# Values of an attention layer in a stage of their own, by seven block products, with output in units of four heads

### What is the reference?

```python
q = h @ Wq + bq; k = h @ Wk + bk; v = h @ Wv + bv        # 512 -> 4096 (32 heads of 128)
q, k = rms_norm(q, gq), rms_norm(k, gk)                  # over all 4096
attn = softmax(einsum('bhqd,bhkd->bhqk', q, k) / sqrt(128))
x = x + (einsum('bhqk,bhkd->bhqd', attn, v) per head, joined) @ Wo + bo
x = x + ffn(conv(x))                                     # grouped convolution, int8 matmul
```

### Which lines change?

Values get a stage of their own between queries and keys and the output. For eight heads at a time, seven block products (each of four groups, six matmuls a group) fill two sets of four PSUM banks in turn; ScalarE and VectorE split their weights, GpSimd makes the sums of weights, and VectorE adds the products together. The four blocks that result are stored to memory and read back in the output stage, a tile of four heads and four groups at a time. The totals of the norm and the first softmax are made within this stage. The output stage has 64 units in each half, of four heads and one group: the attention sum goes to VectorE (bias), ScalarE (high part) and GpSimd (low part). A softmax covers four heads and four groups. Scores are made for two heads at once, and one of the four sums of squares goes from GpSimd to VectorE. In the second half, the tail's first four groups are loaded before the output stage.

```diff
+SETS = HEADS // 4
+OCTS = HEADS // 8
+VW = KT // 2 * VN
+VKS = TERMS * OCTS
...
+                def octet(c):
+                    sp.dma_start(rawv[c % 2][:].rearrange("p a n -> p (a n)"), wv[c]).then_inc(s_rv[c % 2], 16)
+
+                def stored(c, j, tile, at):
+                    sp.dma_start(vd[at[0], at[1]], tile[:].rearrange("p g n -> p (g n)")).then_inc(s_vst[j], 16)
+
+                if h:
+                    sp.wait_ge(s_x1, 16 * h)
+                octet(0)
+                sp.wait_ge(s_wlo, 2 * (h + 1) * HEADS)
+                octet(1)
+                for c in range(OCTS):
+                    if 1 <= c < OCTS - 1:
+                        sp.wait_ge(s_vlo, h * VKS + TERMS * c)
+                        sp.wait_ge(s_vcomb, h * 4 * OCTS + 4 * c)
+                        octet(c + 1)
+                    if c == OCTS - 1:
+                        sp.wait_ge(s_vlo, h * VKS + TERMS * c)
+                        sp.dma_start(yacc[:], xr[h]).then_inc(s_xa, 16)
+                    for j, (idx, tile, at) in enumerate(((3, v22, (2 * c + 1, 1)), (4, vp1, (2 * c, 0)),
+                                                         (5, vu2, (2 * c, 1)), (6, vu3, (2 * c + 1, 0)))):
+                        sp.wait_ge(*vdrained(h, TERMS * c + idx, CG - 1))
+                        stored(c, j, tile, at)
+                        if c == OCTS - 1 and j == 0:
+                            sp.wait_ge(s_vp, h * VKS * CG + CG * (VKS - 3))
+                            sp.dma_start(wor[:], wo[0]).then_inc(s_wr, 16)
+                            sp.wait_ge(s_vst[1], 16 * OCTS * h + 16)
+                            sp.dma_start(vin[0][:].rearrange("p g n -> p (g n)"), vd[0, 0]).then_inc(s_vin[0], 16)
+                if h + 1 == HALVES:
+                    sp.wait_ge(s_fin, 1)
+                    sp.wait_ge(s_x1, 16)
+                    for s in range(SL):
+                        load(s, s)
+                        rows_in(s, s)
+                for j in range(4):
+                    sp.wait_ge(s_vst[j], 16 * OCTS * (h + 1))
+                sp.dma_start(vin[1][:].rearrange("p g n -> p (g n)"), vd[0, 1]).then_inc(s_vin[1], 16)
...
+                pool.wait_ge(s_vp, h * VKS * CG + CG * (VKS - 3))
+                nc.gpsimd.memset(pt[0][:], 0.0).then_inc(s_ptz, 1)
+
+                pool.wait_ge(s_wohi, h * SETS + 1)
+                ptt(wol[0][:], wor[:], rnd(woh[0][:]), ALU.subtract).then_inc(s_wolo, 1)
+                pool.wait_ge(s_vp, (h + 1) * VKS * CG)
+                pool.wait_ge(s_vst[2], 16 * OCTS * (h + 1))
+                pool.wait_ge(s_vst[3], 16 * OCTS * (h + 1))
+                nc.gpsimd.memset(pt[1][:], 0.0).then_inc(s_ptz, 1)
+                if h + 1 == HALVES:
+                    for s in range(SL):
+                        nc.gpsimd.memset(xim[s][:, :, 0:PAD], 0.0)
+                        last = nc.gpsimd.memset(xim[s][:, :, DM + PAD - TPAR + 1:XW], 0.0)
+                    last.then_inc(s_fin, 1)
+
+                def step(i, k):
+                    if live(i, k):
+                        pool.wait_ge(s_oh, TURN * i + (h * UNITS + k + 1))
+                        if k >= 2:
+                            pool.wait_ge(s_y, TURN * i + (h * UNITS + k - 1))
+                        ptt(ol[k % 2][:], ov[k % 2][:], rnd(oh[k % 2][:]), ALU.subtract).then_inc(s_ol, 1)
+                    if k % HG == 5 and live(i, k + HG):
+                        m = k // HG + 1
+                        pool.wait_ge(s_wohi, 2 * i + (h * SETS + m + 1))
+                        ptt(wol[m % 2][:], wor[:], rnd(woh[m % 2][:]), ALU.subtract).then_inc(s_wolo, 1)
...
+            def scores(h, j, bank, first):
+
+                pe.wait_ge(s_k0, 2 * j + (h * HEADS + 2))
+                pe.wait_ge(s_k1, 2 * j + (h * HEADS + 2))
+                pe.wait_ge(s_qt, 4 * j + (2 * h * HEADS + 4))
                 if not first:
-                    pe.wait_ge(s_sev, n + h * HEADS)
...
+                for s in range(2):
+                    for g in range(HG):
+                        for q in range(QUADS):
+                            r = slice(g * P + 32 * q, g * P + 32 * q + 32)
+                            at = slice((s * HG + g) * SEQ, (s * HG + g + 1) * SEQ)
+                            last = mm(ps[32 * q:32 * q + 32, bank, at], qk[0][s][:, r],
+                                      qk[1][s][:, r], start=True, stop=True, tile_position=(0, 32 * q))
...
+                def vproduct(k):
+
+                    product = ORDER[k % TERMS]
+                    blk = {P1: b11, P2: b21, P3: b22, P4: t4, P5: t1, P6: t2, P7: t3}[product]
+                    pe.wait_ge(s_vlo, h * VKS + k + 1)
+                    for g in range(CG):
+                        if k == 0 and g == 0:
+                            pe.wait_ge(s_k1, (h + 1) * HEADS)
+                        elif k == 0 and g == CG - 1:
+                            pe.wait_ge(s_sev, (h + 1) * PAIRS - 1)
+                        elif k == 1 and g == CG - 1:
+                            pe.wait_ge(s_sev, (h + 1) * PAIRS)
+                        elif k == VTOT + 1:
+                            pe.wait_ge(s_mean, 3 * h + 1)
+                        elif k == VTOT:
+                            pe.wait_ge(*vdrained(h, k - 1, g))
+                        elif k >= 2:
+                            pe.wait_ge(*vdrained(h, k - 2, g))
+                        for kt in range(KT // 2):
+                            w = slice(kt * VN, (kt + 1) * VN)
+                            for j, (a, b) in enumerate(((0, wsh), (1, wsh), (0, wsl))):
+                                last = mm(ps[:, vbank(k, g), :], blk[a][:, kt, g * P:(g + 1) * P],
+                                          b[k % 2][:, w], start=kt == 0 and j == 0, stop=kt == 1 and j == 2)
+                        last.then_inc(s_vp, 1)
+
...
+                for k in range(VKS):
+                    if k == VTOT:
+                        totals()
+                    vproduct(k)
+                    if k == 0:
+                        scores(h, PAIRS - 1, BANK[P4], False)
...
+                        n = k // CG
+                        if k % CG == 0:
+                            pe.wait_ge(s_vin[n % 2], 32 * i + (h * 16 * SETS + 16 * (n // 2) + 16))
+                            pe.wait_ge(s_pt, CT * i + (h * SOFTS + n + 1))
+                        if k >= 2:
+                            pe.wait_ge(s_o, TURN * i + (h * UNITS + k - 1))
+                        elif isinstance(i, int) and k == 0:
+                            pe.wait_ge(*vdrained(h, VKS - 1, CG - 1))
...
+                        for hh in range(4):
+                            last = mm(ps[:, OB[k % 2], hh * P:(hh + 1) * P],
+                                      vin[n % 2][:, k % CG, hh * HD:(hh + 1) * HD], pt[n % 2][:, hh, k % CG, :],
                                       start=True, stop=True)
                         last.then_inc(s_pv, 1)
...
+                    u = k - OLEAD
                     if live(i, u):
+                        m = u // HG
+                        if u % HG == 0:
+                            pe.wait_ge(s_wolo, 2 * i + (h * SETS + m + 1))
+                        pe.wait_ge(s_ol, TURN * i + (h * UNITS + u + 1))
                         if u >= 2:
+                            pe.wait_ge(s_ya, TURN * i + (h * UNITS + u - 1))
+                        for hh in range(4):
+                            w = slice(hh * DM, (hh + 1) * DM)
                             for j, (a, b) in enumerate(((oh, woh), (ol, woh), (oh, wol))):
+                                last = mm(ps[:, YB[u % 2], :], a[u % 2][:, hh, :], b[m % 2][:, w],
+                                          start=hh == 0 and j == 0, stop=hh == 3 and j == 2)
                         last.then_inc(s_y, 1)
...
+                def vhigh(k):
+
+                    c, product = k // TERMS, ORDER[k % TERMS]
+                    if product in (P1, P2, P4):
+                        act.wait_ge(s_rv[c % 2], 16 * (OCTS // 2 * h + c // 2 + 1))
+                    else:
+                        act.wait_ge(s_vcomb, h * 4 * OCTS + 4 * c + {P5: 1, P6: 2, P7: 3, P3: 4}[product])
+                    if k == 0:
+                        act.wait_ge(s_proj, h * PRODS + TERMS * (HEADS - 1))
+                    elif k == 1:
+                        act.wait_ge(s_proj, (h + 1) * PRODS)
+                    else:
+                        act.wait_ge(s_vp, h * VKS * CG + CG * (k - 1))
+                    fn(wsh[k % 2][:, 0:VW], vsource(k), ACT.Copy).then_inc(s_vhi, 1)
...
+                def vlow(k):
+
+                    dve.wait_ge(s_vhi, h * VKS + k + 1)
+                    tt(wsl[k % 2][:, 0:VW], vsource(k), rnd(wsh[k % 2][:, 0:VW]), ALU.subtract).then_inc(s_vlo, 1)
...
+                def post(k, g):
+
+                    product, bank = ORDER[k % TERMS], ps[:, vbank(k, g), :]
+                    c = k // TERMS
+                    dve.wait_ge(s_vp, h * VKS * CG + CG * k + g + 1)
```

(223 more changed lines are left out.)

652 lines of the change are left out of this document (288 added, 364 removed).

### What does the profiler show before the change?

The page is one execution under the profiler, slowest core; times in us unless marked ns, Lnnn a source line. Parts: engine busy times, 40 slices in busy tenths (PEclk is TensorE's granted clock), DMA queues, the critical chain, the costliest instruction groups (busy, mean ns, idle before and its releaser), DMA issues.

```text
span 1729.6 us, 33218 instructions
## 1 busy us (share of the span) xinstructions
PE 1619.7 (94%) x11596; PEld 1290.1 (75%) x11596; DVE 1179.9 (68%) x1981; ACT 676.9 (39%) x1316; POOL 920.2 (53%) x679
## 2 busy tenths in 40 slices
PE   4999999986999999999799999998799999999865
PEld 3788887875888888878678888886688888888521
DVE  6766677757666666676677777666776666666576
ACT  4555555542322322223555555553222232322311
POOL 3788888875333234312298888887244333232012
PEclk9999999997999999999999999999899999999998
DMA  2111111122110011102211111112111110110798
GB/s 103 50 49 49 49 49 49 49 84 75 37 49 29 32 49 49 36 13 74 73 49 49 49 49 52 57 49 98 37 49 49 36 49 25 36 49 1 198 233 220
DMA packets 39281, 107.08 MB, mean 62 GB/s; under 512 B 3776, under 2 KB 3904, under 8 KB 39232
## 3 DMA queue, kind: packets, MB, share of 16 engines
q1 hardware_dynamic: 38800, 105.39, 20.5%
q10 hardware_dynamic: 432, 1.05, 0.2%
HBM read 98.04 MB, written 8.39 MB: 62 GB/s over the span
## 4 chain that ended last, share of the span: by engine, by line
PE 83%; DVE 6%; DMA 3%; issue 2%; POOL 2%; SPq 2%; ACT 1%; DVEq 0%; POOLq 0%; ACTq 0%
PE ps L551 34%; PE ps L717 20%; PE ps L686 19%; PE ps L701 6%; DMA xim<-x_scratch 2%; PE ps L572 2%; SPq L359 1%; DVE yacc L1163 1%; POOL acc L448 1%; DVE sc L1021 1%; PE ps L650 1%; DMA raw<-wvo 1%; DVE pt L1153 0%; POOL pt L488 0%; SPq L367 0%
## 5 line engine op out<-in xcount | busy, mean ns | idle before, releaser
L448 POOL TENSOR_TENSOR acc<-acc,sq 128x512 f32<-128x512 f32 x248 | 361.5, 1479 | 78.5 <-ACT sq L819 78.3
L686 PE MATMUL ps<-wv,hTh 128*128 128x512 f32 x1024 | 364.8, 400 | 9.8 <-POOL wv L425 9.8
L897 ACT ACTIVATE oh<-ps,bvp 128x128 fp32r<-128x128 f32 x512 | 159.6, 363 | 507.6 <-PE ps L701 507.5
L422 POOL TENSOR_TENSOR woh<-raw,ones 128x1024 fp32r<-128x1024 f32 x32 | 62.1, 1941 | 512.7 <-PE ps L717 511.0
L1173 DVE SCALAR_TENSOR_TENSOR ol<-ps,cst,oh 128x128 fp32r<-128x128 f32 x512 | 155.9, 346 | 233.3 <-ACT oh L897 232.2
L717 PE MATMUL ps<-woh,oh 128*128 128x512 f32 x512 | 224.8, 439 | 25.3 <-DVE ol L1173 25.3
L686 PEld LDWEIGHTS ps<-wv,hTh 128*128 128x128 f32 x1024 | 195.7, 191 | 55.0 <-POOL wv L425 9.9
L551 PE MATMUL ps<-tTh,wsh 128*128 128x512 f32 x512 | 202.0, 395 | 8.1 <-DVE tTl L1026 5.6
L686 PE MATMUL ps<-wv,hTl 128*128 128x512 f32 x512 | 204.3, 399 | 0.0
L717 PE MATMUL ps<-wol,oh 128*128 128x512 f32 x512 | 203.5, 397 | 0.0
L551 PE MATMUL ps<-tTh,wsl 128*128 128x512 f32 x512 | 201.2, 393 | 0.0
(11 more groups left out here) (130 smaller groups left out, 2842.3 us busy)
## 6 DMA issues: line engine op xcount, KB each, us to landing
raw<-wqk SPq DMA_DIRECT2D x64, 512.0 KB, 3.5
raw<-wvo SPq DMA_DIRECT2D x64, 512.0 KB, 3.5
xim<-x_scratch SPq DMA_DIRECT2D x64, 256.0 KB, 14.8
sc<-x SPq DMA_DIRECT2D x2, 2048.0 KB, 10.1
yacc<-x SPq DMA_DIRECT2D x2, 2048.0 KB, 9.0
xg<-x_scratch SPq DMA_DIRECT2D x16, 256.0 KB, 14.6
out<-zo SPq DMA_DIRECT2D x16, 256.0 KB, 13.7
x_scratch<-yacc SPq DMA_DIRECT2D x1, 2048.0 KB, 7.4
```

Source lines behind the costliest of these rows:

```text
L422: nc.gpsimd.tensor_tensor(hi, raw[s][:, 0:PIECE], ones[:, 0:1].to_broadcast([P, PIECE]), ALU.mult).then_inc(s_cut, 1)
L448: nc.gpsimd.tensor_tensor(a, a, sq[m][:], ALU.add).then_inc(s_acc, 1)
L686: last = mm(ps[:, VB[n % 4], :], a[:, kt, g * P:(g + 1) * P], wv[four % 2][:, b, c], start=kt == 0 and j == 0, stop=kt == KT - 1 and j == 2)
L897: last = fn(oh[u % 2][:, hh, :], ps[:, O0 + u % 2, hh * P:(hh + 1) * P], ACT.Identity, bias=bvp[s][:, hh:hh + 1])
```

### How long did it take before?

| what | us |
|---|---|
| time, median of 3 (lowest, highest) | 1733.5 (1730.56, 1734.59) |
| the profiled execution's own time, its span | 1731.55, 1729.6 |
| TensorE, VectorE, ScalarE, GpSimd busy in it | 1619.7, 1179.9, 676.9, 920.2 |
| first half: the last query and key product ends, the last output product ends | 380.1, 826.5 |
| VectorE's instructions of one softmax (one pair of heads, 512 columns), 430 to 820 | 7.7 |
| TensorE idle for the tail's inputs from memory | 25.5 |

### What did the forecast say?

TensorE was taken to bound the attention part before and the query and key stage still. Sum: 1733.5 - 45.6 (matmuls) - 38 (overlap) + 18 (stall) - 9 (tail) + 8 (VectorE's delays) = 1667 us, range 1632 to 1700.

### Did it help?

Change in run time: +1.6%.

| | median us | runs | ratio to before, 95% interval |
|---|---|---|---|
| before | 1732.15 | 1730.56 to 1734.59 | |
| after | 1759.88 | 1758.86 to 1760.80 | 1.0159 [1.0141, 1.0176] |

The account below looks back on a forecast made before the run.

Parts of the forecast that it names:

- the query and key stage stays bound by TensorE: Stage of queries and keys: claimed that TensorE still limits it after the change; no time was added or taken off.
- the saving of matmuls: Values, each half: 672 matmuls instead of 768, 96 x 0.2375 us saved, 22.8 us a half, 45.6 in all.
- the stages that overlap: Between stages: value products cover the totals and the softmax where TensorE waited; 19 us gained per half, 38 in all.
- VectorE's delays: Output stage: VectorE gets close to its limit, 13.2 us against TensorE's 14.3 for four units; 8 us added.
- Filling the output pipeline: Start of the output stage, behind the last store of values: remains as idle time, about 16 us with what else is left.
- the stall by the tail's loads: Second half: 5 MB in twenty issues queue ahead of the second tile of values, over 20 us; 18 us stall added.
- The tail gained: Tail: the four groups' loads made earlier take about 9 us off it.
- VectorE keeps up with the output stage: Output stage: four units cost VectorE 13.2 us, one 7.7 us softmax included, against TensorE's 14.3.
- The strongest way to slower: Output stage: GpSimd's new work stretches softmax, sums and evictions to 4.5 us a unit; adds 119 us, about 1786; slower 0.06.

### Why was the prediction wrong?

The main cause: one small part of the change, the fourth sum of squares moved from GpSimd to VectorE, slowed the stage of queries and keys from 346.9 to 381.6 and 386.6 us in the two halves. With that addition alone given back to GpSimd, and all the rest of the change kept, the kernel took 1659.4 us instead of 1759.9, and the stage 338.5 and 335.3 us. With the addition alone put into the kernel before, it took 1776.6 us instead of 1733.1.

- **The step that failed: "the query and key stage stays bound by TensorE".** The prediction gave this stage no term; it measured +74.4 us. Before, TensorE was busy there throughout (310.00 of 310 us from 60 to 370), but a circle of VectorE and ScalarE ran beside it with only 0.57 us to spare in each 10.56 us head: VectorE makes the second query row, ScalarE squares and scales it and then copies the first product of the next head, and VectorE can't go on without this copy. The addition was put inside this circle. A head then took 11.25 us where it had no scores, and TensorE was busy for 283.77 of the 310 us. VectorE's share of busy time, 75% in this stage after the change, shows nothing of it: with the same addition put where VectorE waited for ScalarE anyway, the kernel took 1666.0 us, though VectorE was then busy 87% of the stage.
- **The addition was also longer than its shape suggests.** A 128x512 addition of VectorE with an operand from PSUM takes 0.69 us here; this one, with both operands from SBUF, took 0.68 at best, 1.34 in the median and up to 1.80. In the timelines it ends about 0.55 us after GpSimd's addition that runs beside it: GpSimd's 1.30 us addition began at 202.69 and VectorE's at 202.75, which lasted 1.79. In the head where VectorE's began first (at 87.62, GpSimd's at 87.86), VectorE's took 0.68 and GpSimd's 1.60. The Trainium skill ("SBUF — State Buffer", section "SBUF: two separate sides") says that a VectorE instruction with two SBUF inputs and a GpSimd instruction that reads SBUF take a shared port pair as an exclusive lock, so that whichever starts second is blocked for the whole instruction of the other; these rows agree with it. At 0.68 us the addition would have overrun the 0.57 us of slack by 0.11 us a head, 7 us over 64 heads: an estimate from these figures, which no run tried. By it most of the loss comes from the lengthening of an instruction in that place. The trace of before held a warning: from 430 to 820 us the softmax's multiplication from SBUF took 1645 ns in the mean and its subtraction of the same shape 684; at 448.35 and 474.22 GpSimd was splitting weights beside the multiplication, at 464.24 it was idle beside the subtraction.
- **The joint scores made it worse, but are not the cause.** The changed kernel makes the scores for two heads at once. They stand two products into the next head and wait for ScalarE's scaled queries, which the addition made late: TensorE waited 30 times, 61.8 us in all, and the granted clock from 60 to 370 us fell from 1.00 to 0.96. Put one product later, the scores no longer stalled it so, and the kernel took 1719.2 us. With the addition given back to GpSimd the scores stayed where the change has them, and TensorE waited 2.9 us in all for the scaled queries.
- **Right in kind, smaller in size: the saving of matmuls, and the stages that overlap.** Values and output were forecast to gain 57.6 us over both halves, stall and VectorE's delays taken off, and gained 40.8. The value stage took 159.8 us in the first half (416.85 to 576.64), what its 672 matmuls would by the forecast 0.2375 us each (159.6); in fact they started 0.228 us apart, 153 in all, and some 7 us went to the totals, the last scores and waits. Filling the output pipeline took 13.2 us in the first half and 16.1 in the second, where 16 had been set down with what else is left. Of the missing 17 us about 6 were never there to gain: the prediction took the first half's 446 us for both halves, and the second took 440.0 before. The rest is in the output stages: 241.2 us in the first half and, the tail's stall taken off, 237.8 in the second, for 228.5 and 4 us in each set aside for VectorE, less the 3 us saved in the first filling. In the first half the excess is mostly units of 3.62 instead of 3.57 us (3 in all), two units behind waits whose twelve matmuls took 5.46 and 4.48 us in place of 2.74, at a granted clock of 0.50 and 0.63, and two waits of 1.35 and 1.80 us near its end, where the next half's biases stand in VectorE's queue. These were read from the trace and not tested by a run.
- **The sum came close for another reason.** With the addition given back to GpSimd the kernel took 1659.4 us, near the forecast 1667. But of the 71 us that this run's span is shorter than before's, 20 came from the stage of queries and keys, which the prediction left as it was; values and output gained 45 and the tail 11, for 66.6 forecast. So that agreement is in part luck.
- **Right: the stall by the tail's loads.** 18 us were forecast and TensorE waited 17.8 for the second tile of values in the second half, behind twenty loads that the change puts ahead of it in the queue. The working gives only "over 20 us" for the loads and no step from there to 18, so that it fits to 0.2 us is luck. The tail gained 10.4 us, where 9 had been forecast.
- **Right: VectorE keeps up with the output stage.** Its sums took 687 ns and its transposes 701 in the mean, as before; of the 8 us set aside for its delays the waits of 1.35 and 1.80 us show about 3. The strongest way to slower that the prediction named, VectorE's work stretched beside GpSimd until a unit takes 4.5 us, did not come (3.62); the stretching came in the stage of queries and keys, where it had not been looked for.

By stages the forecast was -57.6 for values and output and -9 for the tail, 66.6 less than 1733.5. Measured are -40.8, -10.4, +4.3 at the start and between the halves, and +74.4 in the stage that had no term: +27.5.

### What carries over to other kernels?

Where one engine bounds a stage, look for a circle of two other engines beside it: follow what each of two engines waits for until it closes, and read its slack from the idle time of the step that still waits for the bounding engine (here 0.57 us of 10.56). An instruction moved to an engine with spare time is free only outside that circle; here the same addition cost 100 us ahead of the query row, the stall that it brought on included, and 7 us where its engine was waiting anyway. Where GpSimd will work beside it, take the price of a VectorE instruction with two SBUF operands from rows where GpSimd does so too (1.34 us in the median here), not from rows where it is quiet (0.68).

### What did the hardware show that was not expected?

The stage of queries and keys became shorter than before once the addition was away, 338.5 and 335.3 us against 346.9, though it has as many matmuls. Part is the matmul itself: in the chain of waits of the kernel before, the 42 of a head took 9.87 us (0.235 each), with the addition given back to GpSimd the 84 of two heads took 19.25 (0.229), which makes about 8 us over the 32 heads of a half. In the kernel before, the groups of matmuls with slices of the large tile `hTh` (512 of the 1024 columns of a row) have a median of 396 ns, those with the blocks of `tTh`, which are read whole, 389; the change keeps all blocks in tiles of their own, and all have 389. Whether it is the slice that makes the difference, and why, was not tried.

In the changed kernel a wait of TensorE of only 2.06 us for the scaled queries, ahead of the scores at 397.76, was followed by a lower clock: granted were 1.00 from 395.31 to 397.76, 0.59 from there to 399.50, 0.54 to 401.66 and 1.00 again to 405. Matmuls of 512 columns started 0.43 us apart in between (400.09, 400.52, 400.95), against 0.23 from 401.66 on: the lower of the two levels of the clock (1.2 and 2.4 GHz) and the higher. The granted clock of the stretch from 60 to 370 us was 0.96 with these waits and 1.00 in the run without the addition on VectorE.
